# A four-layer network on one core: attention shifts brought by DMA, a merged attention and mixture stage in groups of two tiles, and the input in four pieces

**Profiler page.** One profiled execution on the slowest core, in us unless ns is written; L12 is line 12 of the kernel. 1 busy time (PEld: TensorE's weight loads), 2 busy tenths in 40 slices (PEclk: granted clock), 3 DMA queues, 4 the chain that ended last, 5 costly groups with the idle time before them and its releaser, 6 DMA issues. The chain is left out here.

```text
span 3390.8 us, 67345 instructions
## 1 busy us (share of the span) xinstructions
PE 2983.7 (88%) x21088; PEld 2221.2 (66%) x21088; DVE 2149.1 (63%) x8138; ACT 1739.2 (51%) x4877; POOL 1280.2 (38%) x1455
## 2 busy tenths in 40 slices
PE   6999979969887999999999698999999965675898
PEld 5888734425544788888888456776666754464676
DVE  4544457634555555555555249998999996897332
ACT  5777734422222655555555267777777642232232
POOL 2121247712200333333333037776677765311000
PEclk9999989955598899999999899988999955897899
DMA  3000033210200000000000000000000000001000
GB/s 104 6 5 5 4 76 75 50 53 1 101 6 0 1 0 0 0 0 0 0 0 1 4 6 6 6 5 6 6 7 5 6 29 1 7 13 30 0 0 25
DMA packets 48457, 55.21 MB, mean 16 GB/s; under 512 B 5369, under 2 KB 33545, under 8 KB 47753
## 3 DMA queue, kind: packets, MB, share of 16 engines
q1 hardware_dynamic: 48288, 53.40, 6.1%
HBM read 48.87 MB, written 4.39 MB: 16 GB/s over the span
## 5 line engine op out<-in xcount | busy, mean ns | idle before, releaser
L1610 POOL TENSOR_TENSOR l2a_probs<-l2a_probs,l2a_inv 128x1024 f32<-128x1024 f32 x128 | 242.2, 1892 | 476.8 <-DVE l2a_inv L1776 476.7
L1721 ACT ACTIVATE l2a_probs<-l2a_s_ps,l2a_nm 128x256 f32<-128x256 f32 x512 | 236.7, 474 | 225.9 <-DVE l2a_nm L1752 225.9
L2482 DVE MAX8 l3a_top<-l3a_work 128x8 f32<-128x128 f32 x1536 | 314.3, 277 | 0.0
L2333 PEld LDWEIGHTS l3a_l2o_ps<-net_arena 128*128 128x128 f32 x2048 | 264.0, 212 | 74.0 <-issue 43.1
L2333 PE MATMUL l3a_l2o_ps<-net_arena 128*128 128x128 f32 x2048 | 275.0, 299 | 42.2 <-ACT net_l1f_gate L2389 37.1
L2200 POOL TENSOR_SCALAR l3a_above<-l3a_score,l3a_top 128x128 f32<-128x128 f32 x512 | 298.7, 601 | 17.0 <-DVE l3a_top L2482 6.6
L2484 DVE MATCH_REPLACE8 l3a_work<-l3a_top,l3a_work 128x128 f32<-128x128 f32 x1024 | 269.0, 276 | 0.0
L2323 PE MATMUL l3a_l2h_ps<-net_cols,net_arena 128*128 (+1 forms) x512 | 247.6, 608 | 10.1 <-PEq L1817 7.6
L2317 PEld LDWEIGHTS l3a_o_ps<-l3a_v,l3a_pT 128*128 128x128 f32 x1024 | 154.4, 223 | 119.4 <-ACT l3a_pT L2380 77.4
L681 ACT ACTIVATE l0a_probs<-l0a_score_ps,l0a_nm 128x128 f32<-128x128 f32 x512 | 179.6, 381 | 73.6 <-DVE l0a_nm L730 73.6
L2425 ACT ACTIVATE net_arena<-l3a_l2h_ps,net_l2f_b 128x512 f32<-128x512 f32 x256 | 173.6, 695 | 79.3 <-PE l3a_l2h_ps L2323 78.9
(11 more groups left out here) (528 smaller groups left out, 7239.0 us busy)
## 6 DMA issues: line engine op xcount, KB each, us to landing
l0f_code<-code_rows SPq DMA_DIRECT2D x32, 512.0 KB, 10.5
l0a_c_in<-ctxT SPq DMA_DIRECT2D x32, 64.0 KB, 1.8
net_arena<-L_w1T SPq DMA_DIRECT2D x1, 2048.0 KB
net_arena<-L_w2T SPq DMA_DIRECT2D x1, 2048.0 KB
l3a_k_in<-ctxT SPq DMA_DIRECT2D x32, 64.0 KB, 1.8
l3a_v_raw<-ctx SPq DMA_DIRECT2D x32, 64.0 KB, 2.0
block_out<-l3b_y SPq DMA_DIRECT2D x32, 64.0 KB
l3h_att<-block_out SPq DMA_DIRECT2D x8, 256.0 KB, 4.9
```

The source lines that it names most:

```text
L1610: pool.tensor_tensor(p[:, :, :], p[:, :, :], per_row(inv[c % 2][a][:, :, :].rearrange("p i o -> p (i o)"), KV), ALU.mult).then_inc(scaled, 1)
L1721: act.activation(probs[c % 2][a][:, 2 * i + odd, :], s_ps[a][odd][:, i * KV:(i + 1) * KV], ACT.Exp, bias=nm[c % 2][a][:, i, odd:odd + 1], ...
L2333: ins = pe.matmul(o2_ps[:, j * D:(j + 1) * D], hidden[x][:, i, j * P:(j + 1) * P], w2[:, expert(u, x), i, :], start=(i == 0), stop=(i == C ...
L2482: ins = dve.max(t[:, step // 2, h, :], src)
```

**Old kernel.**

- measured time, median of 3: 3389.8 us (3388.43 to 3397.67)
- profiled execution, its own time: 3392.57 us, span 3390.8 us
- PE, DVE, ACT, POOL busy: 2983.7, 2149.1, 1739.2, 1280.2 us
- second attention: about 735 to 905 us
- merged stage: first mixture matmul 1898.3 us, last top-8 2840.7 us
- first use of x by DVE: 12.15 us
- POOL product of 128x1024 (L1610), mean: 1892 ns
- ACT, 128x256 from PSUM (L1721), mean: 474 ns
- ACT gelu, 128x512 from PSUM (L2425), mean: 695 ns
- one 512 KB broadcast by DMA (l0f_code), issue to landing, median: 10.5 us

**Task.**

```python
# layer 1 attention, per tile and head (4 heads of 32): a = ig - cumsum(log f),
# top = running max of a, m = top + cumsum(log f)
log_d = where(row >= col, a[col] - top[row], very low)
d = exp(log_d)
c = q @ (k.T / sqrt(32)) * d
n = maximum(sum(c, -1), exp(-m))
out = c / (n + 1e-6) @ v                  # then an RMS norm, a scale, and x += gate * out

# layer 2 mixture: 8 experts, 128 -> 512 -> 128, weight 0 where an expert is not chosen
x += gate * sum_e weight[:, e] * (rows + layer_scale[e] * (gelu(rows @ w1[e] + b1[e]) @ w2[e] + b2[e]))
# layer 3 attention, 16 heads of 8: keys and values from ctx, scores kept only where
# they are at least the 32nd largest of their row, softmax over those, then @ v
s = q @ k.T / sqrt(8)
x += gate * (softmax(where(s >= top_k(s, 32)[..., -1:], s, -inf)) @ v)
```

**Patch.**

- Input: x comes in four DMAs of eight tiles, each with a semaphore of its own, behind the DMAs of the gates; the first normalisation waits for a piece at a time, and TensorE waits for the routers where it first uses them.
- Second attention: one DMA for a pair of tiles writes the negated running maxima to all 128 partitions (four buffers of 128x1024), GpSimd adds the causal mask in place, and ScalarE takes the exponential from there. The two products on TensorE are gone. The 1e-6 of the denominator goes into the stored exponential once, and one VectorE operation does the addition and the maximum of a pair.
- Merged stage: groups of two tiles, four experts of a group in each slot, a lead of four slots. Products into the hidden layer and the gelus have 256 columns instead of 512, additions of experts on GpSimd have half the width and twice the number, and the weights' staging has two buffers.

```diff
@@ -110,18 +110,19 @@
     with ExitStack() as ctx:
         s = Space(nc, ctx, "setup", k)
         gates_raw = s.sb("gates_raw", [P, 8])
-        x_in, gates_in, filled, made, tanh_done = (s.sem(n) for n in (
-            "x_in", "gates_in", "filled", "made", "tanh_done"))
+        gates_in, filled, made, tanh_done = (s.sem(n) for n in (
+            "gates_in", "filled", "made", "tanh_done"))
         with nc.Block() as block:
             zero_last_stage(block, k)
 
             @block.sync
             def _(sp):
-                sp.dma_start(k.x[:, :, :], k.d["x"].rearrange("b p d -> p b d")).then_inc(x_in, 16)
                 sp.dma_start(gates_raw[:, 0:4], k.d["g_xattn"].partition_broadcast(P)).then_inc(gates_in, 16)
                 sp.dma_start(gates_raw[:, 4:8], k.d["g_ffn"].partition_broadcast(P)).then_inc(gates_in, 16)
-                sp.dma_start(k.gates_w[:, :, :], k.d["routers"]).then_inc(x_in, 16)
-                sp.wait_ge(x_in, 32)
+                for i, arrived in enumerate(k.x_in):
+                    some = slice(i * NB // 4, (i + 1) * NB // 4)
+                    sp.dma_start(k.x[:, some, :], k.d["x"][some].rearrange("b p d -> p b d")).then_inc(arrived, 16)
+                k.gates_fetch.start(sp)
 
...
@@ -286,6 +287,8 @@
                 for half in halves:
 
                     for t in range(half.start, half.stop):
+                        if arriving is not None and t % (NB // 4) == 0:
+                            dve.wait_ge(arriving[t // (NB // 4)], 16)
...
                 dve.tensor_tensor(top[:, :], top[:, :], cum[:, :], ALU.add).then_inc(ready, 1)
-                for i, dst in enumerate((k.aT, k.emT)):
-                    dve.wait_ge(turned, i + 1)
-                    dve.tensor_copy(dst[:, :], ps[i][:, 0:P]).then_inc(copied, 1)
+                dve.wait_ge(turned, 1)
+                dve.tensor_copy(k.aT[:, :], ps[0][:, 0:P]).then_inc(copied, 1)
+                dve.wait_ge(turned, 2)
+                dve.tensor_scalar(k.emT[:, :], ps[1][:, 0:P], 1e-6, None, ALU.add).then_inc(copied, 1)
...
-        m_in = [s.sb(f"m_in{i}", [1, G4 * NH * P]) for i in two]
-        future = s.sb("future", [P, NH, P], BF16)
-        ident16 = s.sb("ident16", [P, P], BF16)
+        RING = 4
+        shift = [s.sb(f"shift{i}", [P, 2, NH * P]) for i in range(RING)]
+        future = s.sb("future", [P, NH * P])
...
+                for b in range(PAIRS):
+                    if b >= RING:
+                        sp.wait_ge(d_ready, 2 * (b - RING + 1))
+                    sp.dma_start(shift[b % RING][:, :, :].rearrange("p t n -> p (t n)"),
+                                 k.neg_top[2 * NH * b:2 * NH * (b + 1), :].rearrange("r s -> (r s)").partition_broadcast(P)
+                                 ).then_inc(m_loaded[b % RING], 16)
...
-                pool.memset(future[:, :, :], 0.0).then_inc(filled, 1)
-                pool.tensor_copy(ident16[:, :], k.ident[:, :]).then_inc(made, 1)
+                pool.memset(future[:, :], 0.0).then_inc(filled, 1)
                 pool.wait_ge(filled, 1)
-                pool.affine_select(out=future[:, :, :], in_=future[:, :, :], compare_op=ALU.is_ge, fill=-1e30,
+                pool.affine_select(out=future[:, :].rearrange("p (h s) -> p h s", h=NH),
+                                   in_=future[:, :].rearrange("p (h s) -> p h s", h=NH), compare_op=ALU.is_ge, fill=-1e30,
                                    base=0, pattern=[[0, NH], [1, P]], channel_multiplier=-1).then_inc(made, 1)
+                pool.wait_ge(made, 1)
+
+                def mask(b):
+                    pool.wait_ge(m_loaded[b % RING], 16 * (b // RING + 1))
+                    pool.tensor_tensor(shift[b % RING][:, :, :], shift[b % RING][:, :, :], per_group(future[:, :], 2), ALU.add
+                                       ).then_inc(m_masked, 1)
+                mask(0)
...
                 take_v(0)
                 take_v(1)
                 for b in range(PAIRS):
+                    if b + 2 < PAIRS:
+                        mask(b + 2)
...
             def _(pe):
-                pe.wait_ge(made, 2)
-
-                def shift_rows(n):
-                    g, i = n // G4, n % 2
-                    at = (n % G4) * NH * P
-                    pe.wait_ge(m_loaded[g % 2], 16 * (g // 2 + 1))
-                    if n >= 2:
-                        pe.wait_ge(d_ready, n - 1)
-                    pe.matmul(m_ps[i][:, :], k.ones[0:1, :], m_in[g % 2][:, at:at + NH * P], start=True, stop=False)
-                    pe.matmul(m_ps[i][:, :], ident16[:, :], future[:, :, :].rearrange("p h s -> p (h s)"),
-                              start=False, stop=True).then_inc(m_mm, 1)
...
             @block.scalar
             def _(act):
                 for n in range(NB):
-                    act.wait_ge(m_mm, n + 1)
+                    act.wait_ge(m_masked, n // 2 + 1)
                     if n >= 2:
                         act.wait_ge(c_ready, n - 1)
                     for h in range(NH):
-                        ins = act.activation(decay[n % 2][:, h, :], m_ps[n % 2][:, h * P:(h + 1) * P], ACT.Exp,
+                        ins = act.activation(decay[n % 2][:, h, :], shift[n // 2 % RING][:, n % 2, h * P:(h + 1) * P], ACT.Exp,
                                              bias=k.aT[:, NH * n + h:NH * n + h + 1])
...
-                    dve.tensor_tensor(den[i][:, :], o[:, :, HD:HD + 1].rearrange("p h o -> p (h o)"),
-                                      k.emT[:, 2 * NH * b:2 * NH * (b + 1)], ALU.max).then_inc(den_step, 1)
-                    dve.wait_ge(den_step, 3 * b + 1)
-                    dve.tensor_scalar(den[i][:, :], den[i][:, :], 1e-6, None, ALU.add).then_inc(den_step, 1)
-                    dve.wait_ge(den_step, 3 * b + 2)
+                    dve.scalar_tensor_tensor(out=den[i][:, :], in0=o[:, :, HD:HD + 1].rearrange("p h o -> p (h o)"), scalar=1e-6,
+                                             in1=k.emT[:, 2 * NH * b:2 * NH * (b + 1)], op0=ALU.add, op1=ALU.max
+                                             ).then_inc(den_step, 1)
+                    dve.wait_ge(den_step, 2 * b + 1)
                     dve.reciprocal(inv[i][:, :], den[i][:, :]).then_inc(den_step, 1)
-                    dve.wait_ge(den_step, 3 * b + 3)
+                    dve.wait_ge(den_step, 2 * b + 2)
...
@@ -2061,11 +2061,14 @@
     SC = DA ** -0.5
     BODY = 4
     LAST_LAG = 3
-    AHEAD = 6
+    AHEAD = 4
     FIRST = BODY
     LOOPS = (NB - AHEAD - FIRST) // BODY
-    GROUP = 1 / BODY
-    CHUNKS, EX = 4, 2
+    GT = 2
+    NGT, WIDE, GROUP = NB // GT, GT * P, 1 / GT
+    CHUNKS, EX = 4, E // GT
+    PARTS = 2
+    ADDS = EX
     LOWEST = -3e38
...
-        hidden = [k.arena2[:, i * CHUNKS * BANK:(i + 1) * CHUNKS * BANK].rearrange("p (c n) -> p c n", c=CHUNKS)
-                  for i in two]
+        hidden = [k.arena2[:, i * CHUNKS * WIDE:(i + 1) * CHUNKS * WIDE].rearrange("p (c n) -> p c n", c=CHUNKS)
+                  for i in range(EX)]
         y = [k.l1f_w.w_gate[:, 0:G4, :], k.l1f_w.w_up[:, 0:G4, :]]
-        base = k.l1f_w.w_down[:, 0:G4, :]
-        w_stage, w_sum = s.sb("l2w_stage", [P, G4, E]), s.sb("l2w_sum", [P, NB])
-        wT = s.sb("l2wT", [E, BANK])
-        bias_out = s.sb("l2bias_out", [P, G4, D])
-        stats = s.sb("stats", [P, G4, 6])
-        dif, both, spread, mean, rstd, shift = (s.sb(n, [P, G4]) for n in (
+        base = k.l1f_w.w_down[:, 0:GT, :]
+        w_stage, w_sum = [s.sb(f"l2w_stage{i}", [P, GT, E]) for i in two], s.sb("l2w_sum", [P, NB])
+        wT = s.sb("l2wT", [E, WIDE])
+        bias_out = s.sb("l2bias_out", [P, GT, D])
+        stats = s.sb("stats", [P, GT, 6])
+        dif, both, spread, mean, rstd, shift = (s.sb(n, [P, GT]) for n in (
             "dif", "both", "spread", "mean", "rstd", "shift"))
-        normed = s.sb("normed", [P, G4, D])
+        normed = s.sb("normed", [P, GT, D])
...
-            return (q + u // G4) % NG
+            return (q * (BODY // GT) + u // GT) % NGT
+
+        def first_tile(q, g):
+            return (q * (BODY // GT) + g) % NGT * GT
 
         def expert(u, x):
-            return EX * (u % G4) + x
+            return EX * (u % GT) + x
 
         def in_group(step, at):
 
-            return lambda q, u: step(q, u // G4) if u % G4 == at else None
+            return lambda q, u: step(q, u // GT) if u % GT == at else None
...
                 def stage_weights(q, g):
-                    wait(pool, y_ready, q, G4 * EX / BODY, G4 * EX * g)
-                    wait(pool, wT_mm, q, GROUP, g)
-                    pool.tensor_copy(w_stage[:, :, :], k.weight[:, ds((q + g) % NG * G4, G4), :]).then_inc(w_staged, 1)
+                    wait(pool, y_ready, q, PARTS, GT * PARTS * (g - 1))
+                    wait(pool, wT_mm, q, GROUP, g - 1)
+                    pool.tensor_copy(w_stage[g % 2][:, :, :], k.weight[:, ds(first_tile(q, g), GT), :]).then_inc(w_staged, 1)
 
                 def add_experts(q, u):
```

(130 more changed lines are left out.)

26 lines of the change are left out of this document (12 added, 14 removed).

**Effect.** The kernel now needs 2.8% less time.

| | before | after |
|---|---|---|
| measured, median | 3393.7 us (3388.43 to 3401.12) | 3295.8 us (3292.96 to 3309.48) |
| ratio, 95% interval | | 0.9718 [0.9683, 0.9752] |
| profiled span | 3390.8 us | 3293.2 us |

A forecast was written before the change was run, and what follows sets the result against it. TensorE was taken to bound the second attention; the merged loop had nearly continuous VectorE. Gains of 60 us (attention), 18 (merged stage) and 4 (input) were summed as 3389.8 - 60 - 18 - 4 = 3308 us, range 3270 to 3345.

The forecast's parts named there:

- The forecast said 60 us: Second attention: of 85.5 us taken off TensorE, about 25 are given back, so 60 us are gained.
- 32 us for two: Merged stage: a lead of four slots instead of six saves 2 x 15.8 = 32 us.
- turn-taking of VectorE and TensorE: Second attention: VectorE, nearly 4.8 us a pair, alternates with TensorE's 5.4; with the start it gives back about 25 us.
- a start of 8 us for the first broadcast and mask: Second attention: the first broadcast must land and be masked before the first exponential, some 8 us.
- only more work for GpSimd: Second attention: 16 mask additions of 128x1024, 1.9 us each by another stage, raise GpSimd's 42.75 us to about 73.
- The step that failed: Merged loop: narrower gelus, more weight loads and GpSimd's smaller operations show 0.5 us in each of 28 slots, 14 us lost.
- The forecast's way to 3404 us: Merged loop bound by TensorE and ScalarE, 84 us more; attention gains only 50 us. Chance of slower: 0.04.
- The input: Start: the first quarter of x arrives some 5 us earlier, but weights share the queues, so 4 us gained.
- the loop's term: Merged loop: smaller groups cost 0.5 us in each of 28 slots, 14 us, leaving the merged stage 18 us gained.

**Why the prediction was right, and where its terms were not.**

**The main cause.** TensorE no longer spreads and masks the maxima in the second attention. It was busy 163.64 of 170 us there at a granted clock of 0.50 (1.2 GHz), and the two groups of products taken from it were 66.1 + 19.4 = 85.5 us of that. The stretch from the first to the last product of scores and decay fell from 156.8 to 100.1 us, 56.7 of the 97.6 us of the span. With this part of the change alone the kernel took 3337.1 us instead of 3390.9. The forecast said 60 us.

**The second cause.** The merged stage's mixture leads the attention by four slots instead of six. The forecast took 95 us for six slots, 15.8 each, and 32 us for two; the first top-8 comes 31.3 us sooner after the first mixture product. With groups of two but the lead put back to six the kernel was no faster than before (ratio 1.0012 [0.9995, 1.003]), so the gain is the lead's. In the order of the program the lead can be short because a group of two tiles is finished in two slots; no run has the short lead with groups of four.

**What the attention gives back.** The forecast let 25 of the 85.5 us be lost to turn-taking of VectorE and TensorE and to a start of 8 us for the first broadcast and mask. The stretch gained 56.7 us and the start lost 1.6, so 30 us were given back and 55 gained instead of 60. That the total was near is luck, as what it consists of was not foreseen:

- The start cost 1.6 us, not 8. From the first scan of the gates' stage to the first product of scores and decay it took 11.3 us before (728.3 to 739.6) and 12.9 after (726.7 to 739.6).
- The turn-taking cost nothing. With a GpSimd operation of 2.27 us in place of the mask, one that does not hold VectorE back, TensorE was busy 78.91 of 79 us, a pair of tiles took 5.2 us, and the stretch 80.5 us. Against the 156.8 before, that is a gain of 76.3.
- The remaining 9 us of the 85.5 were not there to win in this stretch. The busy times of the groups overlap: the four of them add up to 172.6 us in the window in which TensorE was busy 163.64, and as a whole its busy time fell by 80.5 us, to 83.11. And the stretch from the first to the last product holds 31 of the 32 tiles.
- The mask's hold, with what follows from it, cost 19.6 us. Here the forecast had only more work for GpSimd, harmless to the others (73 us busy; it was 82.6). The mask addition of 128x1024 takes 2.35 us, not the 1.9 of the product it was read from, and holds back VectorE's product of two SBUF operands: 1.79 us instead of 0.42 in the median. That product stands in the loop in which denominator, product, scores and TensorE's products follow each other. A pair took 6.65 us, TensorE idled 18.6 of 98 us until VectorE had read the scores, and the stretch lasted 100.1 us instead of 80.5 at the same GpSimd busy time.

The Trainium skill, page "SBUF — State Buffer", section "Who interferes with whom", says that VectorE and GpSimd share a port pair as an exclusive lock, which bites when VectorE's instruction has two SBUF inputs and GpSimd's reads SBUF. The trace agrees for the mask: the product with two SBUF inputs waits it out, the one that reads PSUM keeps its 0.42 us. It doesn't agree for the power of 128x12, which reads SBUF too: a product of two SBUF inputs ran inside it in 0.41 us. Why the power doesn't hold it back is not shown.

**The step that failed.** "I let 0.5 us of that show in each of 28 slots: 14 us", for narrower gelus, doubled weight loads and GpSimd's smaller operations. ScalarE did get the work (186 us busy in 250 became 203), but with the lead of six the loop lasted 847.4 us with either group size. VectorE, 96% busy with the top-8 rounds over the whole loop, goes on setting the pace. The smaller groups did cost something in the lead, where no term had it and TensorE is the busiest engine (88 of 100 us): six slots took 99.3 us instead of 95.0.

With the lead of four the loop was 845.0 us in the whole change, and 853.3 and 856.5 us in two other kernels with the same merged stage, so between 2 us less and 9 us more than before. VectorE is busy 818 us in the shortest and in the longest of these loops, and idles 28 us in 846 and 39 in 857, with granted clocks of 0.94 to 0.95 and of 0.91 to 0.94. These loops also hold two more mixture slots than that with the lead of six. The shortest loop is the only one of all these kernels in which the repeated top-8 operations have a median of 272 ns, against 275 or 276. What makes the longer loops longer stays open.

The forecast's way to 3404 us was added up wrongly: its terms give 3402 us with 84 us on top of the 14, and 3388 in their place. The forecast doesn't rest on it.

**The input.** VectorE starts 3.9 us earlier, as forecast (12.15 to 8.24 us). With x in four pieces alone the kernel took 6.5 us less, ratio 0.998 [0.996, 0.9999].

**What no term held.** Between the two traces the gain was 97.6 us where the forecast had 82. The loop gave 16.4 us more than forecast (2.4 gained instead of 14 lost), and the stretch from the last product of scores and decay to the first mixture product gave 6.8 that were in no term. Against them stand the attention (4.9 less), the input (2.4 less) and the lead (0.7 less); 0.4 lie behind the loop. Together these are the 15.6 us between forecast and trace, less than the miss of the loop's term alone.

The 6.8 us come from the row normalisation ahead of the merged stage, which gave 8.1; 1.3 were lost ahead of it. From its start (1851.1 us before, 1795.7 after) to the first mixture product it took 47.2 us before and 39.1 after, and the granted clock was 0.59 before and 0.98 after:

```profile
1850.00:1872.00 22.00, 19.73 (x101) 19.06 (x98) 5.36 (x22) 10.89 (x24) 5.75 (x4) 0.59 0.00 1
...
1795.00:1808.00 13.00, 11.10 (x97) 10.66 (x96) 5.06 (x21) 10.34 (x24) 5.40 (x4) 0.98 0.00 1
```

Without the input's part it was 47.2 us again. The other way, the whole change is 3.9 us ahead where the second normalisation of the first layer begins (413.2 and 409.3 us) and 0.8 us behind at the first product of its mixture (447.65 and 448.47), with a granted clock of 0.91 before and 0.74 after in the 14 us around that normalisation. In the six kernels whose code ahead of the first scan of the gates' stage is that of the kernel before, this scan began anywhere from 724.7 to 734.0 us. So a difference of a few microseconds at one mark can be chance. One profile of each kernel can't say how often either happens; that stays open.

**What to carry to other kernels.**

Taking work off an engine that is busy all through a stretch pays at once. Count what it can pay from the engine's busy time as a whole, as the times of its groups overlap, and ask which loop is left and what the new work stands beside in it: an addition on GpSimd is not free when VectorE has an instruction with two SBUF operands inside the loop, however idle GpSimd was. Where a stage leads another by whole groups, the size of the group bounds how short the start can be. Halving it cost nothing visible in the loop, where VectorE sets the pace, and 0.7 us a slot in the lead, where TensorE is the busiest; the two slots saved were worth far more. Before summing small costs on engines that don't set the pace, ask whether they must show at all.

**What the runs showed of the hardware.**

- VectorE's 128x256 product with two SBUF operands, started during a GpSimd addition of 128x1024, lasted 1.78 us and ended 0.28 us after it; during a GpSimd power of 128x12 and 2.27 us it took 0.41 us.
- GpSimd's addition of 128x1024 took 2.35 us, its product of 128x1024 in another stage 1.89 us.
- A broadcast of 512 KB to 128 partitions landed in 3.5 us in the attention and in 10.5 us in the first mixture; 16 us windows there, one in each trace, have 119 and 191 GB/s, the attention has 70. Four buffers hid it: GpSimd waited for it once, 4.1 us.
- In the normalisation ahead of the merged stage TensorE's granted clock was 0.59 in one kernel and 0.98 in another, with the same code in that stage. Four transposes took 1.09 us at 1.2 GHz and 0.63 us at 2.4 GHz.
